# Top-k attention wave: next heads' score products in TensorE's last three slots, and the last threshold step of each wave on GpSimd, head by head

## The chip, the cores and the metric

The kernel runs on one core of one Trainium2 chip. The metric is device time in microseconds (us): the median of three runs, lower is better. PE is TensorE, DVE is VectorE, ACT is ScalarE, POOL is GpSimd, SP is SyncE, which here only issues DMAs.

## The reference

Two transformer layers on x of 2 sequences x 1024 tokens x 512. Layer 0 is causal attention with grouped heads (32 query heads, 8 key heads, 16 wide) and a dense product with per-token LoRA experts. Layer 1 is an attention in which each query row keeps only the 128 keys with the largest draft score, followed by a feed-forward whose weights are 4-bit codes times block scales. Only layer 1's attention is touched here:

```python
draft = jnp.einsum('bhqd,bhkd->bhqk', qr, kr)
...
draft = draft + jnp.where(causal_future, neg, jnp.asarray(0.0, dtype))
num_remain = max(min(Sq, MIN_REMAIN), Sq - int(Sq * MASK_OUT))
_, draft_indices = jax.lax.top_k(draft, num_remain)
mask = jnp.full((B, H, Sq, Sq), neg, dtype)
...
mask = mask.at[b_idx, h_idx, s_idx, draft_indices].set(0.0)
mask = jnp.where(causal_future[None, None, :, :], neg, mask)
scores = jnp.einsum('bhqd,bhkd->bhqk', qr, kr) / np.sqrt(HD).astype(np.float32) + mask
attn = jax.nn.softmax(scores, axis=-1)
out = jnp.einsum('bhqk,bhkd->bhqd', attn, v)
```

`num_remain` is 128, since max(min(1024, 128), 1024 - 921) = 128.

## The kernel before

Layer 1's attention works in 32 **waves**. A wave w is one pair of query heads (r = 0, 1) of one sequence; its draft scores are 2 x 8 tiles, tile j being 128 query rows by 128(j+1) keys. For tiles j = 1 to 7 (14 in all, `TESTED`) the kernel finds, for each row, a threshold that lets 128 keys through. It guesses one, and corrects it in rounds: ACT counts how many scores lie above the probe (`sign`, L777 to L781, seven tiles of a head, one after another), and POOL moves the ends of a bracket and sets a new probe by interpolation (`bracket`, L829 to L856, a chain of 13 tiny instructions). The fourth count is split: ACT counts head 0, DVE counts head 1 (`count4`, L1022). After it DVE itself computes the last bracket of both heads at once (L1033 to L1059), interleaved with the row maxima that TensorE turns (`parts`). Then comes the **window** (`window`, L934 to L952): DVE tests each of the 14 tiles once more (L943), TensorE writes the scores with all above the probe pushed away into a PSUM slot (`below`, L669 to L674), DVE takes the eight largest that are left (L951). `choose` picks the exact threshold, `select` is a fallback behind a branch, `mask` (L1068) writes 0 or a large negative number, and `store_scores` (L919) copies the raw scores of wave w+2 from PSUM to S; masks and stores alternate.

All engines run **turns**, one per wave. In turn w DVE does count4, window, masks of wave w and the stores of wave w+2. ACT does the exponentials of wave w-1 and the 49 signs of wave w+1, two behind each exponential: sign m stands in slot m // 2. POOL does the brackets of wave w+1. TensorE walks through 20 **slots** i = 0 to 19. In slot i it multiplies probabilities by values (`values(i)`, L719), writes the transposed scores of slot i+2 (`scores`, L696 to L703), in slots 4 to 12 the 14 products of the window (`below`), in slots 3, 7, 14 and at the end `rows(p)` (L728), the transposed output that DVE's `normalise(p)` (L926, L930) waits for, and the draft scores of wave w+2 (`stored_scores`, L652, L655), products 0 to 3 in slot 17, 4 to 7 in slot 18, 8 to 11 in slot 19, and 12 to 15 in slots 0 and 1 of the next turn. The score slots in PSUM are two, so product n waits until DVE has stored n-2. Each engine works in the order of its code; `values(i)` waits for exponential i, `normalise(0)` stands directly ahead of the window, `normalise(3)` inside count4.

Sign 14 opens the second round of head 0; it waits for `t_ready_1`, which POOL increments behind the first bracket of that head. The first sign of a wave waits for `t_ready_1` too, from the copy of the guesses at the head of POOL's `wave` (L881 to L893). TensorE, ACT and DVE run turns 2 to 29 as a loop of four turns, so that they jump back between turns 5 and 6, 9 and 10, and so on; POOL runs its waves as a loop of two and jumps between an odd wave and the next.

Of the kernel before, what the change touches and what calls it, by code (L numbers as in the profile page):

```python
# [93 lines left out]
def kernel_program(nc, poly, x, wqkv0, wo0, wup, gate_lora, expert_bias, lora_b, wqkv1, wo1,  # L94
# [10 lines left out]
    with ctx:  # L105
# [397 lines left out]
        STORES_AT = {NSTEP - 3: range(0, 4), NSTEP - 2: range(4, 8), NSTEP - 1: range(8, 12)}  # L503
        LATE_STORES_AT = {0: range(12, 14), 1: range(14, NTILE)}
# [6 lines left out]
        def pair_buffers(c):  # L511
# [20 lines left out]
            for e in "pv":  # L532
# [3 lines left out]
            for n in ["counted", "reached", "theta", "minus", "excess"]:  # L536
                b[n] = sb(c, n, [P, 2, NB])
# [107 lines left out]
        def pair_tensor(pe, b):  # L645
# [212 lines left out]
        def pair_gpsimd(pool, b):  # L858

            g = nc.gpsimd  # L860
            credit(pool, 1, "t_ready", "t4_ready")
            g.memset(b["minus"][:, :, :], -1.0)
            for j in range(1, NB):
# [16 lines left out]
            def wave(w, k):  # L880
# [11 lines left out]
                for r in range(2):  # L892
                    pool.sem_inc(sem("t_ready_1"), 1)  # L893
                for rnd in range(3):
                    for r in range(2):
                        pool.wait_ge(sem("signed_1"), CREDIT + w * SIGNS + rnd * NTEST + (r + 1) * (NB - 1))
                        stand_alone(pool)
                        g.tensor_tensor(b["probe", k][:, r, 1, 1:NB], b["excess"][:, r, 1:NB], b["cnt", k][:, r, 1:NB],  # L898
                                        ALU.subtract)
                        pool.drain()  # L900
                        bracket(pool, b, k, slice(r, r + 1))
# [5 lines left out]
            with pool.Fori(0, WAVES // 2) as t:  # L907
                for k in range(2):
                    wave(t * 2 + k, k)

        def pair_vector(v, b):
# [102 lines left out]
            def count4(w, k, between):  # L1014

                v.wait_ge(sem("t4_ready_1"), CREDIT + w * 2 + 2)
                for j in range(1, NB):
                    if j % 3 == 1 and j > 1:
                        v.drain()
                    if j == 4:  # L1020
                        between()
# [3 lines left out]
                v.drain()  # L1025
# [843 lines left out]
```

## Time and profile before

| what | value |
|---|---|
| median of three runs | 4334.63 us (4329.17 to 4338.93) |
| profiled execution | 4340.44 us, of which span 4338.9 us |
| busy over the span | PE 3356.3, DVE 2766.7, ACT 2114.4, POOL 1897.1 us |
| turns 1 to 29 of layer 1's attention | from 1478.2 to 3475.2 us of the span |
| the chain that ended last, by engine | issue 29%, POOL's sequencer 16%, PE 15%, POOL 6%, DVE 6% |

A turn is counted here from the start of DVE's first count in count4. Rows of the timeline give the start in us from the span's start, the duration in us, engine, line, operation, output and inputs; in brackets stands how long the engine was idle before it and what released it. "issue" means that nothing in the profile explains the idle time. Rows of a view by windows give the stretch, its length, then for PE, weight loads, DVE, ACT and POOL the busy time in us (and instructions), then the granted TensorE clock as a share of full speed, the DMA share and GB/s. Rows of idle time give the releaser, us in total and how many times.

### The profile page before, as it was taken

What the parts mean: (1) busy time and instruction counts of PE and PEld (TensorE: products, weight loads), DVE (VectorE), ACT (ScalarE), POOL (GpSimd) and SP (SyncE); (2) the same over time, 40 slices, a digit from 0 to 9 for tenths busy, and PEclk for the clock granted to TensorE, in tenths of its full rate; (3) what the DMA queues carried; (4) which work ended last, traced back from release to release, by engine and by line L of the source; (5) the groups of instructions that cost most, each with busy time, mean ns of one, the idle gap of its engine ahead of it and who ended that gap; (6) DMA issues with size and microseconds to landing.
All of it is one profiled execution on the core that took longest, in us unless ns stands there. A gap on an engine that the chain in (4) does not pass through costs nothing.

```text
span 4338.9 us, 75651 instructions
## 1 busy us (share of the span) xinstructions
PE 3356.3 (77%) x20024; PEld 1488.1 (34%) x20241; DVE 2766.7 (64%) x6637; ACT 2114.4 (49%) x4642; POOL 1897.1 (44%) x4116
## 2 busy tenths in 40 slices
PE   6878999998765567676676777767677778899998
PEld 3433333333332223233332333333233333334443
DVE  4656666663365878778787787878778783860001
ACT  0103444444114878677776777777777751000000
POOL 7777777777873434343443434343343420000000
PEclk8778999999876678678776777777777777999999
DMA  3234232221232000000000000000000003010003
GB/s 84 64 71 69 52 60 52 49 50 48 72 83 64 9 20 17 15 19 12 21 11 20 11 20 17 15 19 12 20 11 20 12 5 107 29 42 0 0 0 87
DMA packets 296046, 150.70 MB, mean 35 GB/s; under 512 B 235072, under 2 KB 256576, under 8 KB 295520
## 3 DMA queue, kind: packets, MB, share of 16 engines
q1 hardware_dynamic: 288352, 122.91, 13.2%
q0 software_dynamic: 7168, 22.03, 1.8%
q8 instruction: 177, 2.90, 0.3%
q14 instruction: 349, 2.86, 0.2%
HBM read 102.12 MB, written 41.94 MB: 33 GB/s over the span
## 4 chain that ended last, share of the span: by engine, by line
issue 29%; POOLq 16%; PE 15%; POOL 6%; DVE 6%; DVEq 2%; DMA 1%; SPq 1%; ACT 0%; ACTq 0%
POOLq L852 7%; PE banks L1613 5%; PE banks L1624 4%; PE banks L1535 2%; PE banks L267 2%; POOL pmove L839 2%; POOLq L840 1%; POOL pgap L848 1%; POOLq L847 1%; POOLq L845 1%; DVE w_down L1666 1%; DVE down_above L1660 1%; POOLq L856 1%; POOL pflag L836 1%; POOLq L854 1%
## 5 line engine op out<-in xcount | busy, mean ns | idle before, releaser
L779 ACT ACTIVATE junk<-S,probe 128x256 bf16<-128x256 f32 (+6 forms) x1568 | 1277.8, 821 | 119.8 <-POOLq L893 85.9
L652 PE MATMUL banks<-K,Q 128*128 128x512 bf16 (+3 forms) x1348 | 506.4, 420 | 471.6 <-DVE y L943 240.3
L919 DVE TENSOR_SCALAR_CACHE_REDUCE S<-banks 128x640 f32<-128x640 f32 (+7 forms) x512 | 381.9, 753 | 147.4 <-PE banks L655 147.1
L898 POOL TENSOR_TENSOR probe<-excess,cnt 128x7 f32<-128x7 f32 x192 | 39.1, 203 | 958.5 <-ACT junk L779 957.6
L1363 ACT ACTIVATE gPT<-banks 128x1024 f32<-128x1024 f32 x320 | 299.4, 936 | 301.8 <-PE banks L1281 190.7
L788 ACT ACTIVATE PT<-banks 128x512 f32<-128x512 f32 (+1 forms) x640 | 347.6, 543 | 194.4 <-PE banks L703 185.0
L1613 PE MATMUL banks<-ffn_x,w_gu 128*128 128x512 f32 x896 | 397.4, 603 | 45.0 <-DVE h L1679 32.8
L943 DVE TENSOR_SCALAR_CACHE_REDUCE y<-S,probe 128x256 bf16<-128x256 f32 (+6 forms) x448 | 393.7, 879 | 48.5 <-issue 2.7
L719 PE MATMUL banks<-PT,V 128*32 128x128 f32 x4608 | 317.9, 322 | 94.1 <-ACT PT L788 68.8
L951 DVE MAX8 top<-banks 128x8 f32<-128x256 f32 (+6 forms) x448 | 371.6, 830 | 27.5 <-issue 16.9
L652 PEld LDWEIGHTS banks<-K,Q 128*128 128x128 bf16 x1472 | 154.3, 115 | 665.7 <-DVE y L943 267.5
L1406 DVE TENSOR_REDUCE gmax<-banks 128x1 f32<-128x512 f32 (+3 forms) x432 | 280.0, 669 | 145.6 <-PE banks L1252 90.0
L1068 DVE TENSOR_SCALAR M<-S,theta 128x640 bf16<-128x640 f32 (+7 forms) x512 | 259.6, 517 | 93.3 <-issue 92.0
L851 POOL TENSOR_TENSOR pgap<-pgap,minus 128x7 f32<-128x7 f32 x192 | 301.7, 1571 | 27.3
L779 ACT ACTIVATION_READ_ACCUMULATOR junk<-S,probe 128x1 f32 x1568 | 302.6, 193 | 0.0
L703 PE MATMUL banks<-identb,M 128*128 128x128 bf16 x2304 | 278.2, 248 | 6.9 <-issue 6.9
L655 PE MATMUL banks<-causalb,identb 128*128 128x128 bf16 x960 | 254.4, 268 | 27.0 <-DVE S L919 19.2
L697 PE MATMUL banks<-Q,K 128*128 128x512 bf16 (+1 forms) x640 | 273.3, 427 | 0.0
L696 PE MATMUL banks<-NM,ones 3*128 3x512 bf16 (+1 forms) x640 | 270.8, 423 | 2.0 <-DVE M L1068 2.0
L1613 PEld LDWEIGHTS banks<-ffn_x,w_gu 128*128 128x128 f32 x896 | 170.6, 193 | 271.1 <-issue 219.2
L1249 PE MATMUL banks<-gK,gQ 128*128 128x512 bf16 (+3 forms) x706 | 219.3, 340 | 49.7 <-DVE gmax L1406 29.6
L658 PE MATMUL banks<-y,far_below 128*128 128x512 bf16 (+3 forms) x673 | 250.0, 375 | 1.6
(219 smaller groups left out, 5948.1 us busy)
## 6 DMA issues: line engine op xcount, KB each, us to landing
gQ<-qkT SPq DMA_DIRECT2D x128, 128.0 KB, 4.1
Q<-qkT SPq DMA_DIRECT2D x256, 64.0 KB, 2.1
qkT<-parts SPq DMA_DIRECT2D x96, 160.0 KB, 2.4
o<-attended SPq DMA_DIRECT2D x32, 256.0 KB, 3.1
K<-qkT SPq DMA_DIRECT2D x256, 32.0 KB, 2.0
gate_up_weights<-dq_res POOLq DMA_DIRECT2D x32, 224.0 KB, 2.4
w_gu<-gate_up_weights SPq DMA_DIRECT2D x14, 512.0 KB, 7.9
xin<-in_x SPq DMA_DIRECT2D x16, 256.0 KB, 2.8
```

Of the source, the lines that this page charges most:

```text
L652: mm = nc.tensor.matmul(ps[:, lo:hi], b["Q", k][:, r, j * P:(j + 1) * P], b["K", k][:, lo:hi], start=True, stop=not (diagonal or lacking i ...
L719: mm = nc.tensor.matmul(PAIR_OT[32 * g:32 * g + 32, :], b["V", k % 2][:, c, :], b["PT", slot(s)][:, r, at:at + P], start=(c == 0), stop=(c ...
L779: nc.scalar.activation(b["junk", (m + k) % 2][:, 0:width(j)], b["S", k % 2][:, r, x:x + width(j)], ACT.Sign, bias=b["probe", k % 2][:, r, ...
L788: nc.scalar.activation(b["PT", slot(s)][:, :, 0:wide], score_T(s)[:, :, 0:wide], ACT.Exp).then_inc(sem("p_ready_1"), 1)
L851: tt(gap[:, :, 1, :], gap[:, :, 1, :], b["minus"][:, rs, 1:NB], ALU.pow)
L852: pool.drain()
L919: dve.tensor_scalar(b["S", k % 2][:, r, x:x + width(j)], score_ps(n)[:, 0:width(j)], 1.0, None, ALU.mult, ALU.max, accum_out=b["max", k % ...
L943: dve.tensor_scalar(b["y", n % 3][:, 0:width(j)], b["S", k % 2][:, r, SCOL[j]:SCOL[j] + width(j)], b["probe", k % 2][:, r, 0, j:j + 1], No ...
L951: dve.max(b["top"][:, r, j, 0:WINDOW], score_ps(q)[:, 0:width(j)]).then_inc(sem("s_used_1"), 1)
L1363: nc.scalar.activation(b["PT", slot(s)][:, :, 0:wide], score_banks(s).rearrange("p a (h q) -> p (a h) q", h=2)[:, :, 0:wide], ACT.Exp).the ...
L1406: dve.tensor_reduce(dst, src, AX.X, ALU.max).then_inc(sem("max_done_0"), 1)
L1613: mm = nc.tensor.matmul(banks[:, 2 * u + m % 2, :], b["w"][:, u, c, m * P:(m + 1) * P], b["x", k][:, c, :], start=(c == 0), stop=(c == KC ...
```

## The change

Four things change.

1. TensorE's products of wave w+2 all stand in slots 17, 18 and 19 (0 to 3, 4 to 9, 10 to 15); none is left for the next turn.
2. DVE's bracket behind count4 is gone. The four instructions on `parts` are spread over the count; `normalise(3)` and the increment of `parts_ready_h` follow the fifth count instead of preceding the fourth. DVE increments a new semaphore `counted_1`.
3. POOL computes the last bracket as it does the others, one head at a time: that of head 0 when ACT has counted it, that of head 1 behind `counted_1`, each followed by an increment of `t5_ready_1`. The window waits for the first ahead of tile 0 and for the second ahead of tile 7. POOL does both ahead of the first bracket of wave w+1.
4. The guesses of wave w+1 (`set_up`) are copied ahead of these two brackets, and POOL's loop runs one pair of waves less, with the last two waves written out.

```diff
-        STORES_AT = {NSTEP - 3: range(0, 4), NSTEP - 2: range(4, 8), NSTEP - 1: range(8, 12)}
-        LATE_STORES_AT = {0: range(12, 14), 1: range(14, NTILE)}
+        STORES_AT = {NSTEP - 3: range(0, 4), NSTEP - 2: range(4, 10), NSTEP - 1: range(10, NTILE)}
...
-                    if before and following and i in LATE_STORES_AT:
-                        for n in LATE_STORES_AT[i]:
-                            stored_scores(n, w + 1, (k + 1) % PAIR_BUFFERS, store_tile(w - 1))
...
+            def above(r, k):
+                g.tensor_tensor(b["probe", k][:, r, 1, 1:NB], b["excess"][:, r, 1:NB], b["cnt", k][:, r, 1:NB],
+                                ALU.subtract)
+                pool.drain()
+                bracket(pool, b, k, slice(r, r + 1))
+
+            def wave(w, k, more):
                 for rnd in range(3):
                     for r in range(2):
...
+                        above(r, k)
...
+                if more:
+                    set_up(w + 1, 1 - k)
+                pool.wait_ge(sem("signed_1"), CREDIT + (w + 1) * SIGNS)
+                stand_alone(pool)
+                above(0, k)
+                pool.sem_inc(sem("t5_ready_1"), 1)
+                pool.wait_ge(sem("counted_1"), CREDIT + w + 1)
+                stand_alone(pool)
+                g.tensor_tensor(b["probe", k][:, 1, 1, 1:NB], b["cnt", k][:, 1, 1:NB], b["target"][:, 1, 1:NB], ALU.subtract)
+                pool.drain()
+                g.tensor_tensor(b["probe", k][:, 1, 1, 1:NB], b["probe", k][:, 1, 1, 1:NB], b["probe", k][:, 1, 1, 1:NB], ALU.add)
+                pool.drain()
+                bracket(pool, b, k, slice(1, 2))
+                pool.sem_inc(sem("t5_ready_1"), 1)
...
-                dve.tensor_copy(b["top"][:, :, 1:NB, WINDOW], b["probe", k % 2][:, :, 0, 1:NB])
                 for n in range(NTEST + 2):
+                    if n in (0, NTEST // 2):
+                        r = n // (NTEST // 2)
+                        v.wait_ge(sem("t5_ready_1"), CREDIT + w * 2 + r + 1)
+                        dve.tensor_copy(b["top"][:, r, 1:NB, WINDOW], b["probe", k % 2][:, r, 0, 1:NB])
                     v.drain()
...
                 for j in range(1, NB):
-                    if j % 3 == 1 and j > 1:
+                    if 1 < j < 5:
                         v.drain()
...
-                tt(b["probe", k][:, 0, 1, 1:NB], b["excess"][:, 0, 1:NB], b["cnt", k][:, 0, 1:NB], ALU.subtract)
...
-                tt(probe[:, :, 0, :], probe[:, :, 0, :], gap[:, :, 0, :], ALU.subtract)
-                v.drain()
+                    if j == 5:
+                        between()
+                        v.drain().then_inc(sem("parts_ready_h"), 1)
+                v.drain().then_inc(sem("counted_1"), 1)
```

Two places of the program show what moved. The first is TensorE between product 11 and the second slot of the next turn; L652 and L655 are the draft products, L719 `values`, L696 to L703 `scores`, L728 `rows(3)`. Before:

```order
L666 REGISTER_ALU
L652 MATMUL banks<-K1,Q1 128x512
L652 MATMUL banks<-K1,Q1 128x256
L655 MATMUL banks<-causalb,identb 128x128
L725 REGISTER_ALU
L728 MATMUL banks<-identf,OT1 128x128
L714 ISA
L715 REGISTER_ALU
L719 MATMUL banks<-PT0,V1 32x128 x4
L691 REGISTER_ALU
L696 MATMUL banks<-NM1,ones 128x512
L697 MATMUL banks<-Q3,K3 128x512
L703 MATMUL banks<-identb,M 128x128 x4
L666 REGISTER_ALU
L652 MATMUL banks<-K1,Q1 128x512
L652 MATMUL banks<-K1,Q1 128x384
L655 MATMUL banks<-causalb,identb 128x128
```

Now, at the end of the same turn (the lines are numbered one lower):

```order
L665 REGISTER_ALU
L651 MATMUL banks<-K1,Q1 128x512 x2
L654 MATMUL banks<-causalb,identb 128x128
L724 REGISTER_ALU
L727 MATMUL banks<-identf,OT1 128x128
L713 ISA
L714 REGISTER_ALU
L718 MATMUL banks<-PT0,V1 32x128 x4
L690 REGISTER_ALU
L695 MATMUL banks<-NM1,ones 128x512
L696 MATMUL banks<-Q3,K3 128x512
L702 MATMUL banks<-identb,M 128x128 x4
```

The 128x896 and 128x1024 products (512 + 384 and 512 + 512 columns) have moved ahead of `rows(3)`; behind it only `values` and `scores` stand.

The second place is GpSimd at the end of an odd wave in its loop, from the last probe of the third round to the branch back. Before, the branch (L907) and the next wave's guesses followed at once, and then its first bracket. Now:

```order
L851 TENSOR_TENSOR probe<-probe,pgap 128x7
L878 ISA
L884 ISA [waits started,mask_ready_1]
L884 COPY probe<-guess 128x2x8
...
L893 TENSOR_TENSOR probe<-excess,cnt 128x7 [waits started,signed_1]
...
L916 TENSOR_TENSOR probe<-cnt,target 128x7 [waits started,counted_1]
L918 TENSOR_TENSOR probe<-probe 128x7
...
L851 TENSOR_TENSOR probe<-probe,pgap 128x7
L924 REGISTER_ALU
L924 COMPARE_AND_BRANCH
```

Two brackets, the second of them behind `counted_1`, stand between the guesses and the branch; the first bracket of the next wave comes behind both and the branch.

## Rows read from the trace of the kernel before
**Rows 1.** Windows: turns 1 to 29 together, then 13, 14, 15 and 16.

```profile
1478.25:3475.17 1996.92, 1410.44 (x10473) 627.08 (x10617) 1575.58 (x4293) 1487.15 (x3597) 806.55 (x2581) 0.75 0.07 16
2300.58:2374.43 73.85, 50.51 (x373) 22.35 (x372) 54.46 (x151) 53.33 (x130) 28.43 (x93) 0.72 0.07 16
2374.43:2442.74 68.31, 47.35 (x345) 20.93 (x351) 54.33 (x149) 48.81 (x120) 27.25 (x86) 0.75 0.08 17
2442.74:2509.43 66.69, 48.95 (x378) 22.07 (x381) 54.25 (x151) 52.17 (x125) 27.73 (x89) 0.77 0.07 16
2509.43:2578.80 69.37, 49.54 (x345) 21.48 (x351) 54.43 (x151) 51.17 (x125) 28.47 (x89) 0.71 0.07 17
```

**Rows 2.** Timeline of DVE in turn 13: bracket after count4, normalise(0), first test.

```profile
2307.34 0.17 DVE L1033 TENSOR_TENSOR probe<-excess,cnt 128x7 f32<-128x7 f32 x1 [0.27 <-issue]
...
2310.77 0.18 DVE L926 RECIPROCAL rs<-banks 128x4 f32<-128x4 f32 x1 [0.15 <-issue]
...
2311.51 0.48 DVE L943 TENSOR_SCALAR_CACHE_REDUCE y<-S,probe 128x256 bf16<-128x256 f32 x1
```

**Rows 3.** Source L919, idle before the last stores, turns 13 to 16 in this order.

```profile
  PE banks L655: 6.4, 2
...
  PE banks L655: 2.0, 2
...
  PE banks L655: 0.7, 1
...
  PE banks L655: 5.0, 2
```

**Rows 4.** Timeline of PE, turn 14: after the jump, slot 0's end, first window product.

```profile
2362.20 0.65 PE L719 MATMUL banks<-PT,V 128*32 128x128 f32 x8 [3.68 <-issue]
...
2365.45 0.39 PE L703 MATMUL banks<-identb,M 128*128 128x128 bf16 x2 [1.31 <-issue]
...
2386.15 0.39 PE L652 MATMUL banks<-K,Q 128*128 128x256 bf16 x1 [7.17 <-DVE y L943]
```

**Rows 5.** Timeline of POOL: starts of two brackets in a row; guesses without, with jump.

```profile
1400.80 0.20 POOL L898 TENSOR_TENSOR probe<-excess,cnt 128x7 f32<-128x7 f32 x1 [0.30 <-issue]
...
1406.69 0.20 POOL L898 TENSOR_TENSOR probe<-excess,cnt 128x7 f32<-128x7 f32 x1 [0.30 <-ACT junk L779]
...
2357.75 0.20 POOL L887 COPY probe<-guess 128x16 f32 x1 [0.43 <-issue]
...
2435.91 0.20 POOL L887 COPY probe<-guess 128x16 f32 x1 [3.76 <-DVE M L1068]
```

**Rows 6.** Timeline of ACT: sign 14 of wave 14; first sign of wave 16.

```profile
2317.24 0.50 ACT L779 ACTIVATE junk<-S,probe 128x256 bf16<-128x256 f32 x1
...
2436.64 0.51 ACT L779 ACTIVATE junk<-S,probe 128x256 bf16<-128x256 f32 x1 [5.42 <-POOLq L893]
```

**Rows 7.** ACT's exponentials 7 to 17 of turn 13 (source L788): idle before them.

```profile
  PE banks L703: 2.9, 3
```

**Rows 8.** Timeline: PE's first store product, turn 13; DVE's first store, turns 13 to 16.

```profile
2344.17 0.31 PE L652 MATMUL banks<-K,Q 128*128 128x128 bf16 x1
...
2346.53 0.29 DVE L919 TENSOR_SCALAR_CACHE_REDUCE S<-banks 128x128 f32<-128x128 f32 x1
...
2420.76 0.29 DVE L919 TENSOR_SCALAR_CACHE_REDUCE S<-banks 128x128 f32<-128x128 f32 x1
...
2488.77 0.29 DVE L919 TENSOR_SCALAR_CACHE_REDUCE S<-banks 128x128 f32<-128x128 f32 x1
...
2553.80 0.29 DVE L919 TENSOR_SCALAR_CACHE_REDUCE S<-banks 128x128 f32<-128x128 f32 x1
```

**Rows 9.** POOL's power: ns min/median/max (source L851); beside a test, beside masks.

```profile
L851 POOL TENSOR_TENSOR pgap<-pgap,minus x192: 1507/1509/2005, 1386.1 to 3530.0; 128x7 f32<-128x7 f32 x192
...
2329.88 1.51 POOL L851 TENSOR_TENSOR pgap<-pgap,minus 128x7 f32<-128x7 f32 x1
...
2354.62 2.00 POOL L851 TENSOR_TENSOR pgap<-pgap,minus 128x7 f32<-128x7 f32 x1
```

More of the change, by code:

```diff
@@ L531, in pair_buffers @@
                 b["PT", n] = sb(c, f"PT{n}", [P, 2, 2 * P])
-            for e in "pv":
+            for e in "p":
                 b[f"{e}flag"] = sb(c, f"{e}flag", [P, 2, 2, NB])
@@ L535, in pair_buffers @@
                 b[f"{e}gap"] = sb(c, f"{e}gap", [P, 2, 2, NB])
-            for n in ["counted", "reached", "theta", "minus", "excess"]:
+            for n in ["counted", "reached", "theta", "minus", "excess", "target"]:
                 b[n] = sb(c, n, [P, 2, NB])
@@ L860, in pair_gpsimd @@
             g = nc.gpsimd
-            credit(pool, 1, "t_ready", "t4_ready")
+            credit(pool, 1, "t_ready", "t4_ready", "t5_ready")
             g.memset(b["minus"][:, :, :], -1.0)
+            g.memset(b["target"][:, :, :], TARGET)
             for j in range(1, NB):
@@ L878, in pair_gpsimd, with set_up @@
             pool.drain()
-            def wave(w, k):
+            def set_up(w, k):
                 pool.wait_ge(sem("mask_ready_1"), CREDIT + (w - 2) * NTILE + 1)
@@ L897, in wave @@
                         stand_alone(pool)
[L898 to L901, printed above, removed]
+                        above(r, k)
                         if rnd < 2:
@@ L905, in wave @@
                             pool.sem_inc(sem("t4_ready_1"), 1)
-            with pool.Fori(0, WAVES // 2) as t:
+                if more:
[12 more added lines that the diff above has]
+                pool.sem_inc(sem("t5_ready_1"), 1)
+            set_up(0, 0)
+            with pool.Fori(0, WAVES // 2 - 1) as t:
                 for k in range(2):
-                    wave(t * 2 + k, k)
+                    wave(t * 2 + k, k, True)
+            for k in range(2):
+                wave(WAVES - 2 + k, k, k == 0)
         def pair_vector(v, b):
@@ L1014, in count4 @@
             def count4(w, k, between):
+                top, rest = b["max", k][:, :, :], b["rest"][:, :, :]
+                part = [b["parts"][:, :, :, n].rearrange("p j r -> p r j") for n in range(3)]
+                v.wait_ge(sem("max_in_psum_1"), CREDIT + 2 * w)
                 v.wait_ge(sem("t4_ready_1"), CREDIT + w * 2 + 2)
                 for j in range(1, NB):
-                    if j % 3 == 1 and j > 1:
+                    if 1 < j < 5:
                         v.drain()
+                    if j == 1:
+                        dve.tensor_scalar(part[0], top, -1.0, None, ALU.mult)
+                    if j == 2:
+                        dve.scalar_tensor_tensor(rest, top, -1.0, part[0], ALU.mult, ALU.subtract)
+                    if j == 3:
+                        dve.tensor_copy(part[1], rest)
                     if j == 4:
-                        between()
+                        dve.tensor_tensor(part[2], rest, part[1], ALU.subtract)
                     dve.tensor_scalar(b["y", j % 3][:, 0:width(j)], b["S", k][:, 1, SCOL[j]:SCOL[j] + width(j)],
@@ L1024, in count4 @@
                                       accum_out=b["cnt", k][:, 1, j:j + 1])
-                v.drain()
-                v.wait_ge(sem("signed_1"), CREDIT + (w + 1) * SIGNS)
-                v.wait_ge(sem("max_in_psum_1"), CREDIT + 2 * w)
-                ts, tt = dve.tensor_scalar, dve.tensor_tensor
-                top, rest = b["max", k][:, :, :], b["rest"][:, :, :]
-                part = [b["parts"][:, :, :, n].rearrange("p j r -> p r j") for n in range(3)]
-                probe, ends, gap = b["probe", k][:, :, :, 1:NB], b["ends", k][:, :, :, :, 1:NB], b["vgap"][:, :, :, 1:NB]
@@ L1038, in count4 @@
-                ts(flag[:, :, 1, :], value, FROZEN, None, ALU.is_lt)
-                for end in range(2):
-                    tt(move[:, :, end], probe, ends[:, :, end], ALU.subtract)
-                dve.scalar_tensor_tensor(rest, top, -1.0, part[0], ALU.mult, ALU.subtract)
-                v.drain()
-                for end in range(2):
-                    tt(move[:, :, end], move[:, :, end], flag[:, :, end:end + 1, :].to_broadcast([P, 2, 2, NB - 1]), ALU.mult)
-                dve.tensor_copy(part[1], rest)
```

21 lines of the change are left out of this document (1 added, 20 removed).

## Prediction

> **What bounds the kernel now.** I read the page first, then the windows of single turns, then the timelines of DVE, TensorE, ACT and GpSimd over one period of four turns. The change touches layer 1's attention alone. Its turns 1 to 29 take 1996.9 us; four turns in a row take 73.85, 68.31, 66.69 and 69.37, and in each DVE is the fullest engine with 54.3 us [rows 1]. So DVE's own chain sets most of a turn, and what matters is what DVE waits for. Three things stand out. First, DVE spends from L1033 to normalise(0) 3.4 us on the bracket [rows 2]. Second, ahead of its last stores it waits 6.4, 2.0, 0.7 and 5.0 us for TensorE [rows 3]. The 6.4 is TensorE's jump back in its loop, which stands between product 11 and products 12 to 15: 3.68 us to the first values, and 1.31 more inside slot 0 [rows 4]. The 5.0 and most of the 2.0 come by another road: GpSimd's jump (3.76 us idle ahead of the guesses, 0.43 without one) [rows 5] holds ACT's first sign for 5.42 us [rows 6], the exponential behind it and so slot 1. Third, TensorE and ACT have slack early in a turn: TensorE waits 7.17 us for the first window test [rows 4].
>
> **DVE's share.** The bracket's 3.4 us go. The four instructions on parts now stand between counts, at about 0.1 each, two more drains cost some 0.15 each, and the window's copy is split: 0.8 in all (an estimate from the spacing of the small instructions between L1033 and normalise(0)). DVE gains 2.6 us ahead of the window, in every turn. The first window test was at 10.9 us of the turn (2311.51 - 2300.58) [rows 1, 2] and would be at 8.3.
>
> **Does the window wait for GpSimd?** A bracket takes 5.9 us from start to start [rows 5]. Head 0's is done long before: it follows the guesses, which stood at 2357.75, 16.7 us ahead of turn 14 [rows 1, 5]. Head 1's starts when the count ends, at 7.4 (6.8 before, at L1033, plus the longer count) [rows 1, 2], needs 5.9 and 0.35 for the doubling, and is ready at 13.7. The window needs it at tile 7, behind seven tests and five maxima; that is about a third of the way from the first test (10.9) to the first store (45.95) [rows 8], so 12 us behind the window's start (an estimate), at 20. Covered, with 6 us to spare. Its cost on this path is nothing.
>
> **What is queued behind GpSimd's new wait.** This is the step that I weigh most. The first bracket of wave w+1, head 0, now stands behind both last brackets of wave w. Without a jump it ends at 13.7 + 5.9 = 19.6, so sign 14 starts at 19.8. Before, it started at 2317.24, 16.7 us into turn 13 [rows 1, 6]. And GpSimd's jump has moved from ahead of the guesses to this very place: behind an odd wave's brackets, 3.3 us more (3.76 - 0.43) [rows 5]. In odd turns sign 14 starts at 23.1. ACT works in order, so exponentials 8 and on, and with them TensorE's slots 8 to 19, go with it. The window's products of head 1 (slots 8 to 12) then come just as DVE asks for them, or in odd turns 3 us late, and slot 17 with store product 0 moves out.
>
> How far? From sign 14 to the first store product it is 26.9 us (2317.24 to 2344.17) [rows 6, 8]. In that stretch ACT waited 2.9 us for TensorE, which waited for DVE's tests [rows 7]. With ACT late and DVE early those waits have no reason, so I take 24.0, and 0.4 for the product itself: DVE's first store starts no earlier than 24.4 after sign 14, at 44.2 in even turns and 47.5 in odd ones. On DVE's own chain it would be 2.6 earlier than now. Now it is at 45.95, 46.33, 46.05 and 44.43 in turns 13 to 16 [rows 1, 8], so DVE alone would give 43.4, 43.7, 43.4 and 41.8. ACT's bound is later everywhere.
>
> **The late stores.** All six late products now come behind product 9 without a jump between. TensorE needs under 1 us for each, less than DVE's mask and store. I take the four waits of rows 3 as gone. What is left of a turn behind the first store: 73.85 - 45.95 - 6.4 = 21.5, 68.31 - 46.33 - 2.0 = 20.0, 66.69 - 46.05 - 0.7 = 19.9, 69.37 - 44.43 - 5.0 = 19.9.
>
> **Where TensorE's jump goes.** It now falls behind its last product, ahead of slots 0 to 3. The last product can start when two stores and a mask are still ahead of DVE, some 2 to 3 us before the turn ends (an estimate). Without a jump, slots 0 to 3 at up to 2.3 us each (slot 0: 2362.20 to 2365.84, less 1.31) [rows 4] end near 7, and rows(0) is there when normalise(0) asks at 7.7: nothing lost, but little to spare. With a jump 5.0 us are added (3.68 + 1.31): normalise(0) and the window are some 3.3 us late in turns 14, 18 and so on. DVE's first store there is at 46.33 - 2.6 + 3.3, about 47; this is later than ACT's 44.2.
>
> **The sum.** Turn 13: 47.5 + 21.5 = 69.0. Turn 14: 47.0 + 20.0 = 67.0. Turn 15: 47.5 + 19.9 = 67.4. Turn 16: 44.2 + 19.9 = 64.1. Together 267.5, or 66.9 a turn, and 1939 for 29 turns against 1996.9 [rows 1]: 58 less. Turn 0 and turn 31 have DVE's 2.6 each and no store; turn 30 ends on ACT's and GpSimd's chain and gives nothing. That is 63 us less. The profiled execution, 4340.4 us with its 4338.9 of span, would be at 4277; the median lies 5.8 under it, so I forecast **4272 us**.
>
> **A rule that speaks against the change.** GpSimd's power takes 1.51 us at the median and 2.00 at most; beside a test it took 1.51, beside masks 2.00 [rows 9]. The Trainium skill's page "SBUF — State Buffer", section "SBUF: two separate sides", says that VectorE, in a two-port mode or with two SBUF inputs, and GpSimd share one pair of ports under an exclusive lock, so that the later one blocks for the whole instruction. By that rule the brackets beside the window could be blocked again and again; the rows agree with it for masks only, and the moved brackets stand beside tests.
>
> **Rivals.**
>
> A, clean gain. ACT catches up because ScalarE has room (49 to 53 us busy of 67 to 74) [rows 1], and TensorE's jump is hidden. Then DVE's chain decides: (43.4 + 21.5) + (43.7 + 20.0) + (43.4 + 19.9) + (41.8 + 19.9) = 253.6, for 29 turns 1839, 158 less, with the ends 163: 4172. Against it: from sign 14 on ACT has a sign or an exponential ready nearly all the time, so there is no room just there.
>
> B, ACT keeps its waits. If the 2.9 us [rows 7] stay, turns 13, 15 and 16 cost 2.9 more and turn 14 has its store at 47.1: 276.3 for four turns, 2003 for 29. The ends give 5 back: 4336, no change. For it: DVE needs longer for head 1's tests than ACT for five slots, so TensorE may meet DVE again in slots 11 and 12.
>
> C, slower: GpSimd is later still. Its two brackets and the next one stand in a row between counted_1 and sign 14; every us on them is a us on three of four turns. If each of some 24 instructions in the two brackets were blocked for the length of the shortest test (0.48 us [rows 2]), sign 14 would be 11.5 later, turns 13, 15 and 16 too, turn 14 by 8.7: 43.2 for four turns, 313 for 29, and 4585. It decides already from 3 us on sign 14 (1.5 a bracket): then the gain is zero. Against it stands the 1.51 beside a test [rows 9]. A longer jump of GpSimd, whose loop body grows by four brackets, would act in the same place in odd turns only.
>
> **How the numbers follow.** My forecast, with its own range 4240 to 4305: 0.50. A, or a half way to it (4172 to 4240): 0.15. B, or a half way to it (4305 to 4337): 0.21. C (over 4343): 0.14. A range of 4205 to 4330 leaves out about 0.2. A measurement tells 0.2%, or 9 us, from no change. Faster by more: 0.50 + 0.15 + 0.12 of B = 0.77. Within: 0.09. Slower: 0.14.
>
> **What the changed profile would show.** L1033 to L1059 gone, and the first test about 8.3 us into a turn, 11 to 12 behind TensorE's jump, where L926 waits for L728. No wait at tile 7 for GpSimd. The first brackets of a wave start at 13.7 or 17 into the turn instead of being done by 6, ACT waits for t_ready ahead of sign 14 for 6 us or more, and no longer 5.4 ahead of the first sign. DVE waits 1 to 3 us ahead of its first store, TensorE then for ACT; the waits of 6.4 and 5.0 ahead of the last stores are gone. Turns near 69, 67, 67 and 64. If sign 14 starts by 17 in every turn, my main cost is wrong and A holds; if ACT still waits for TensorE between exponentials 8 and 17, B; if a bracket beside the window takes over 7.5 us, C.

## The result, and the profile after

The changed kernel takes 4225.83 us at the median of 4 runs (4222.53 to 4231.95), against 4331.90 (4 runs, 4325.81 to 4338.93) for the kernel before: a ratio of 0.9756, with a 95% interval of 0.9737 to 0.9776. The forecast was 4272 with a range of 4205 to 4330. The sign and the range held. The likeliest case's own range, 4240 to 4305, did not: the gain is 106 us where 60 were forecast.

The windows of the changed kernel's turns 1 to 29, then of turns 13, 14, 15 and 16 (length, then busy time of PE, PEld, DVE, ACT, POOL, granted clock, DMA share, GB/s), answer to [rows 1]:

```profile
1470.61:3360.42 1889.81, 1515.81 (x10499) 650.67 (x10613) 1515.13 (x3885) 1473.55 (x3596) 1103.49 (x3422) 0.72 0.07 17
2250.47:2318.40 67.93, 52.89 (x353) 22.68 (x355) 52.51 (x136) 50.65 (x124) 39.62 (x121) 0.68 0.07 17
2318.40:2385.24 66.84, 51.08 (x373) 22.00 (x378) 52.19 (x136) 51.14 (x124) 37.50 (x118) 0.76 0.07 17
2385.24:2451.48 66.24, 53.65 (x364) 22.82 (x367) 52.17 (x136) 50.88 (x124) 37.82 (x116) 0.68 0.07 17
2451.48:2513.68 62.20, 51.31 (x364) 22.16 (x367) 52.12 (x137) 50.84 (x124) 37.75 (x119) 0.75 0.08 18
```

The 29 turns became 107.1 us shorter (1996.92 to 1889.81), and the work around them 10.8. Of these 10.8, 6.7 lie ahead of turn 0, which starts at 1418.27 before and 1411.58 after, in work that the change does not aim at; the start of turn 0 lies between 1405.7 and 1426.6 in the profiled executions of this document. In the 29 turns DVE is busy 60.5 us less (1575.58 to 1515.13), and idle 46.7 less. POOL is busy 297 us more, since it now does the last brackets.

The timeline of POOL from the end of turn 13's count, of the changed kernel. These are head 1's last bracket and, behind the loop's jump, the first bracket of wave 14:

```profile
2257.65 0.20 POOL L916 TENSOR_TENSOR probe<-cnt,target 128x7 f32<-128x7 f32 x1 [5.49 <-DVEq L1060]
...
2261.42 1.51 POOL L847 TENSOR_TENSOR pgap<-pgap,minus 128x7 f32<-128x7 f32 x1
...
2263.42 0.21 POOL L851 TENSOR_TENSOR probe<-probe,pgap 128x7 f32<-128x7 f32 x1
2266.79 0.20 POOL L893 TENSOR_TENSOR probe<-excess,cnt 128x7 f32<-128x7 f32 x1 [3.16 <-issue]
```

The same stretch on DVE, from the first window test to the copy of head 1's probes at tile 7, and ACT's sign 14:

```profile
2258.49 0.48 DVE L966 TENSOR_SCALAR_CACHE_REDUCE y<-S,probe 128x256 bf16<-128x256 f32 x1
...
2268.79 0.15 DVE L960 COPY top<-probe 128x7 f32<-128x7 f32 x1
```

```profile
2272.58 0.51 ACT L775 ACTIVATE junk<-S,probe 128x256 bf16<-128x256 f32 x1 [8.26 <-POOLq L852]
```

DVE starts its window 8.0 us into the turn instead of 10.9 and passes tile 7 at 18.3 without a wait for GpSimd: the bracket it needs there is done at 13.2. ACT is the engine that is held. It stands 8.26 us for `t_ready`, and sign 14 comes 22.1 us into turn 13, where it came at 16.7 [rows 6].

DVE's first stores in turns 13 to 16 (timeline of the changed kernel), answering to [rows 8]:

```profile
2297.18 0.29 DVE L939 TENSOR_SCALAR_CACHE_REDUCE S<-banks 128x128 f32<-128x128 f32 x1
...
2365.65 0.29 DVE L939 TENSOR_SCALAR_CACHE_REDUCE S<-banks 128x128 f32<-128x128 f32 x1
...
2431.84 0.29 DVE L939 TENSOR_SCALAR_CACHE_REDUCE S<-banks 128x128 f32<-128x128 f32 x1
...
2494.03 0.29 DVE L939 TENSOR_SCALAR_CACHE_REDUCE S<-banks 128x128 f32<-128x128 f32 x1 [1.86 <-PE banks L654]
```

They lie 46.7, 47.2, 46.6 and 42.6 us into their turns. The stores themselves no longer wait as they did in [rows 3]. DVE's largest waits in turns 1 to 29, first before the change (engine, line, releaser: us in total, times, longest):

```profile
DVE S L919 <- PE banks L655: 135.8, 102, 5.9
DVE M L1068 <- issue: 89.2, 29, 3.8
DVE rs L926 <- PE banks L728: 40.6, 29, 1.7
```

and after it:

```profile
DVE rs L946 <- PE banks L727: 60.4, 35, 4.6
DVE S L939 <- PE banks L654: 57.4, 38, 2.2
DVE M L1068 <- PE banks L702: 53.0, 19, 3.7
DVE top L974 <- PE banks L657: 49.2, 54, 2.6
DVE M L1068 <- issue: 34.2, 10, 3.9
```

Three things changed. The stores wait 78 us less. The maxima of the window (L974), which waited for TensorE 9.9 us before, wait 49.2 for products that are held behind sign 14 (6.5 in the experiment that starts sign 14 early). L946 waits 20 us more: to the 1.3 us of every turn come 3.2 to 4.6 (22.3 together) at `normalise(0)` in the six turns 6, 10, 14, 18, 22 and 26, those behind TensorE's jump. The wait at the masks (L1068) is the same 89 and 87 us, now partly put down to TensorE. By turns, the maxima wait for TensorE as follows, first in turn 13 and then in turn 16:

```profile
DVE top L974 <- PE banks L657: 3.5, 3, 2.0
...
DVE top L974 <- PE banks L657: 0.2, 1, 0.2
```

This is where the hold on sign 14 reaches DVE: in the window's maxima of head 1 in odd turns, and hardly at all in turn 16. In turn 14 TensorE and DVE show:

```profile
2318.76 0.42 PE L718 MATMUL banks<-PT,V 128*32 128x128 f32 x1 [3.36 <-issue]
2321.77 0.65 PE L718 MATMUL banks<-PT,V 128*32 128x128 f32 x7 [2.60 <-issue]
...
2329.32 0.42 PE L727 MATMUL banks<-identf,OT 128*128 128x128 f32 x1
```

```profile
2329.78 0.18 DVE L946 RECIPROCAL rs<-banks 128x4 f32<-128x4 f32 x1 [4.30 <-PE banks L727]
```

The jump shows as 3.36 us and, three microseconds on and within slot 0, as 2.60 more; before it was 3.68 and 1.31 [rows 4].

### The profile page after: what moved, and what is told of

Same layout as the page of the kernel before. It is cut to its first block, busy times and chain, and to the rows that moved or that the text cites. A ratio compares the mean times of both kernels' runs of the same rounds, so it can differ in the third digit from the quotient of the medians.

```text
span 4221.0 us, 76649 instructions
## 1 busy us (share of the span) xinstructions
PE 3455.1 (82%) x20053; PEld 1509.7 (36%) x20241; DVE 2698.8 (64%) x6189; ACT 2101.2 (50%) x4642; POOL 2225.8 (53%) x5045
## 4 chain that ended last, share of the span: by engine, by line
POOLq 22%; issue 19%; PE 15%; POOL 8%; DVE 6%; DVEq 2%; DMA 2%; SPq 1%; ACT 0%; ACTq 0%
POOLq L848 9%; PE banks L1613 5%; PE banks L1624 5%; POOL pmove L835 3%; POOLq L836 2%; PE banks L1535 2%; POOL pgap L844 2%; PE banks L267 2%; POOLq L843 2%; POOLq L841 2%; POOL pflag L832 2%; POOL pmove L838 2%; POOLq L852 1%; POOLq L850 1%; POOLq L895 1%
## 5 line engine op out<-in xcount | busy, mean ns | idle before, releaser
L651 PE MATMUL banks<-K,Q 128*128 128x512 bf16 (+3 forms) x1377 | 534.8, 432 | 251.0 <-DVE S L939 159.7
L718 PE MATMUL banks<-PT,V 128*32 128x128 f32 x4608 | 346.7, 347 | 164.1 <-ACT PT L784 129.1
L939 DVE TENSOR_SCALAR_CACHE_REDUCE S<-banks 128x640 f32<-128x640 f32 (+7 forms) x512 | 381.4, 752 | 70.2 <-PE banks L654 67.9
L974 DVE MAX8 top<-banks 128x8 f32<-128x256 f32 (+6 forms) x448 | 371.7, 830 | 66.4 <-PE banks L657 50.9
L847 POOL TENSOR_TENSOR pgap<-pgap,minus 128x7 f32<-128x7 f32 x256 | 394.0, 1539 | 36.7 <-issue 0.4
L1068 DVE TENSOR_SCALAR M<-S,theta 128x640 bf16<-128x640 f32 (+7 forms) x512 | 260.4, 518 | 94.9 <-PE banks L702 54.3
L651 PEld LDWEIGHTS banks<-K,Q 128*128 128x128 bf16 x1472 | 145.2, 112 | 478.9 <-DVE S L939 301.3
L702 PE MATMUL banks<-identb,M 128*128 128x128 bf16 x2304 | 297.4, 260 | 0.0
L695 PE MATMUL banks<-NM,ones 3*128 3x512 bf16 (+1 forms) x640 | 289.5, 452 | 4.3 <-DVE M L1068 4.3
L696 PE MATMUL banks<-Q,K 128*128 128x512 bf16 (+1 forms) x640 | 291.2, 455 | 0.0
L654 PE MATMUL banks<-causalb,identb 128*128 128x128 bf16 x960 | 261.5, 276 | 25.4 <-DVE S L939 19.1
L702 PEld LDWEIGHTS banks<-identb,M 128*128 128x128 bf16 x2304 | 224.1, 116 | 100.1 <-issue 58.4
```

What stands on the lines that cost most here:

```text
L651: mm = nc.tensor.matmul(ps[:, lo:hi], b["Q", k][:, r, j * P:(j + 1) * P], b["K", k][:, lo:hi], start=True, stop=not (diagonal or lacking i ...
L702: mm = nc.tensor.matmul(out[:, r, at:at + P], b["M"][:, r, x:x + P], identb[:, :], start=False, stop=(r == 1 and j == 2 * p + 1))
L718: mm = nc.tensor.matmul(PAIR_OT[32 * g:32 * g + 32, :], b["V", k % 2][:, c, :], b["PT", slot(s)][:, r, at:at + P], start=(c == 0), stop=(c ...
L847: tt(gap[:, :, 1, :], gap[:, :, 1, :], b["minus"][:, rs, 1:NB], ALU.pow)
L939: dve.tensor_scalar(b["S", k % 2][:, r, x:x + width(j)], score_ps(n)[:, 0:width(j)], 1.0, None, ALU.mult, ALU.max, accum_out=b["max", k % ...
L974: dve.max(b["top"][:, r, j, 0:WINDOW], score_ps(q)[:, 0:width(j)]).then_inc(sem("s_used_1"), 1)
```

## The experiments

The theory was that of the prediction: stores without a jump between them gain, DVE's bracket gains, and GpSimd's order and jump give a part back through sign 14. Rivals were that one part makes the whole gain, and that the hold on sign 14 costs nothing. Ratios are against the kernel before, timed on the same chip. Versions timed on different chips are better compared by their ratios, since the kernel before took between 4331.90 and 4339.42 us there. "Mean turn" is that of turns 1 to 29, 68.86 before and 65.17 after the change.

### Each part alone

**Bracket moved, products back in the next turn.** On the changed kernel:

```diff
-        STORES_AT = {NSTEP - 3: range(0, 4), NSTEP - 2: range(4, 10), NSTEP - 1: range(10, NTILE)}
+        STORES_AT = {NSTEP - 3: range(0, 4), NSTEP - 2: range(4, 8), NSTEP - 1: range(8, 12)}
+        LATE_STORES_AT = {0: range(12, 14), 1: range(14, NTILE)}
...
+                    if before and following and i in LATE_STORES_AT:
+                        for n in LATE_STORES_AT[i]:
+                            stored_scores(n, w + 1, (k + 1) % PAIR_BUFFERS, store_tile(w - 1))
```

> The changed kernel with one part undone: products 12 to 15 go back to slots 0 and 1 of the next turn; the last brackets stay on GpSimd. Changed kernel 4226 us, before 4332. My theory (two parts that add up, less what GpSimd's queue takes): DVE still has its 2.6 us ahead of the window, ACT is still held at sign 14 until 19 or 22 us into the turn, and the waits ahead of the last stores come back in turns 13, 17, ... (about 6 us) and partly in the others: about 67.4 us a turn, 4290 us (4270 to 4310). Rival, the bracket's move is worth nothing because ACT's delay takes it all: 4325 to 4335. Rival, the late stores are worth nothing: 4226.

Measured: 4277.02 us, ratio 0.9871 (0.9839 to 0.9904), mean turn 66.50. Its turns 13 to 16:

```profile
2267.13:2339.33 72.20, 50.65 (x361) 22.58 (x366) 52.55 (x136) 52.27 (x130) 37.63 (x118) 0.74 0.07 16
2339.33:2403.14 63.81, 49.42 (x361) 22.07 (x366) 52.21 (x135) 49.37 (x120) 37.56 (x118) 0.76 0.08 17
2403.14:2470.19 67.05, 50.96 (x364) 22.75 (x366) 52.48 (x138) 50.77 (x125) 37.33 (x118) 0.75 0.08 17
2470.19:2533.06 62.87, 46.26 (x357) 20.49 (x362) 52.21 (x136) 50.03 (x125) 37.96 (x117) 0.81 0.08 18
```

In turn 13 a wait for TensorE ahead of a last store is back:

```profile
2332.23 1.09 DVE L943 TENSOR_SCALAR_CACHE_REDUCE S<-banks 128x896 f32<-128x896 f32 x1 [5.15 <-PE banks L655]
```

In turn 14 nothing waits for `rows(0)`, and that turn is 3.0 us shorter than the changed kernel's.

**Products moved, bracket left to DVE.** On the kernel before, the same two tables the other way round:

```diff
-        STORES_AT = {NSTEP - 3: range(0, 4), NSTEP - 2: range(4, 8), NSTEP - 1: range(8, 12)}
-        LATE_STORES_AT = {0: range(12, 14), 1: range(14, NTILE)}
+        STORES_AT = {NSTEP - 3: range(0, 4), NSTEP - 2: range(4, 10), NSTEP - 1: range(10, NTILE)}
```

> The kernel before with the first part alone: all products in slots 17 to 19, VectorE still computes the last bracket of both heads. My theory: the waits of 6.4, 2.0, 0.7 and 5.0 us ahead of the last stores go, first stores stay near 46, 46, 46 and 44 us, turn 14 loses about 1 us to TensorE's jump ahead of slots 0 to 3: 66.2 us a turn, 4255 us (4240 to 4275). Rival, the late waits only move into the window or behind slot 0: over 4300. Rival, this part is the whole gain: 4226 or less.

Measured: 4247.94 us, ratio 0.9787 (0.9749 to 0.9825); turns 13 to 16 take 67.6, 66.1, 65.7 and 64.1. The late waits are gone, and behind TensorE's jump `normalise(0)` waits 0.66 us only:

```profile
2347.63 0.18 DVE L922 RECIPROCAL rs<-banks 128x4 f32<-128x4 f32 x1 [0.66 <-PE banks L727]
```

So the products carry most: alone they give 2.1%, the bracket alone 1.3%, both 2.4% instead of 3.4. Some 20 of the 40 us that are missing are TensorE's jump (six turns at 3.4 us, from the experiment that writes out its loop): with products 12 to 15 ahead of it, it falls on slots 0 to 3, where DVE's own bracket hid it. With both parts DVE asks for `rows(0)` before TensorE has it.

### GpSimd's order and its jump

**The first bracket ahead of the wait for the count.** On the changed kernel, GpSimd does wave w+1's first bracket as soon as ACT's six signs are in, ahead of its wait for `counted_1`:

```diff
+            def first(w, k):
+                pool.wait_ge(sem("signed_1"), CREDIT + w * SIGNS + (NB - 1))
+                stand_alone(pool)
+                above(0, k)
+                pool.sem_inc(sem("t_ready_1"), 1)
...
+                        if (rnd, r) == (0, 0):
+                            continue
...
+                if more:
+                    first(w + 1, 1 - k)
                 pool.wait_ge(sem("counted_1"), CREDIT + w + 1)
```

> The changed kernel with one thing moved in GpSimd's order: the first bracket of wave w+1, head 0, stands ahead of the wait for counted_1 instead of behind head 1's last bracket. If GpSimd's queue is what holds ACT at sign 14 (my theory), ACT's waits of 5.5 to 8 us there go, DVE's waits inside the window fall from 3 to 9 us to under 2, the first stores move to about 43.5, 46, 43.5 and 41 us, and a turn takes 63.5: about 4178 us (4160 to 4200). Rival, VectorE's own chain or TensorE's clock sets the turn and ACT's wait is slack: within 10 us of 4226. Rival, head 1's last bracket now comes too late for tile 7 of the window: DVE waits there and the kernel is slower than 4226.

Measured: 4178.73 us, ratio 0.9654 (0.9617 to 0.9691), mean turn 63.71. Its turns 13 to 16:

```profile
2228.62:2292.55 63.93, 49.65 (x354) 21.11 (x356) 52.15 (x135) 50.87 (x124) 37.82 (x120) 0.74 0.08 18
2292.55:2358.37 65.82, 49.89 (x373) 21.50 (x377) 52.14 (x135) 50.99 (x124) 37.29 (x118) 0.79 0.08 17
2358.37:2420.89 62.52, 50.92 (x364) 21.45 (x367) 52.17 (x135) 50.75 (x124) 37.46 (x117) 0.75 0.08 18
2420.89:2483.40 62.51, 50.81 (x364) 21.99 (x367) 52.33 (x137) 51.33 (x124) 38.23 (x119) 0.75 0.08 18
```

ACT no longer waits ahead of sign 14, which starts at 13.7 (at 17.6 in turn 14, behind TensorE's jump). Turns 13 and 15 lose 4.0 and 3.7 us, turn 14 1.0, turn 16 nothing. In turn 16, then, sign 14 was not what held the first store (42.6 into the turn, 42.7 here). DVE's rows there, of this kernel:

```profile
2461.30 0.48 DVE L1079 TENSOR_SCALAR M<-S,theta 128x128 bf16<-128x128 f32 x2 [1.34 <-issue]
2463.59 0.29 DVE L950 TENSOR_SCALAR_CACHE_REDUCE S<-banks 128x128 f32<-128x128 f32 x1 [1.81 <-issue]
```

No other engine is named for these 1.34 and 1.81 us, which stand behind DVE's branch over `select`. The changed kernel has 1.34 and 1.86 in the same two places, put down to TensorE there, although its product 0 is done 0.49 us ahead of the store. So these gaps are taken here as DVE's own.

**GpSimd's loop written out.** Order as in the changed kernel, but no jump:

```diff
-            with pool.Fori(0, WAVES // 2 - 1) as t:
-                for k in range(2):
-                    wave(t * 2 + k, k, True)
+            for w in range(WAVES - 2):
+                wave(w, w % 2, True)
```

> The changed kernel with GpSimd's loop of two waves written out, so that it never jumps back in this stage; nothing else differs. If the jump behind the last brackets costs what I said (3.3 us less one drain's time, in odd turns), sign 14 starts at 19.2 us in odd turns too instead of 22, odd turns end about 2.7 us earlier, 1.4 a turn: 4186 us (4175 to 4200). Rival, the jump is hidden behind other waits: within 8 us of 4226. Rival, fetching a longer instruction stream costs as much as the jump: 4226 or more.

Measured: 4183.06 us, ratio 0.9649 (0.9618 to 0.9681); turns 13 to 16 take 64.7, 65.9, 63.2 and 62.5. Sign 14 starts 19.1 to 19.2 into each of them, and still waits:

```profile
2253.49 0.51 ACT L775 ACTIVATE junk<-S,probe 128x256 bf16<-128x256 f32 x1 [5.29 <-POOLq L852]
```

Taking out the jump alone gives 43 us, the other order 47 (46 and 44 by the ratios), and the two intervals overlap nearly wholly. In these looped kernels, then, a sign 14 at 19.2 costs next to nothing over one at 13.7; one at 22 in every other turn costs over 40 us.

**More work on the same stretch.** On the changed kernel, two more powers on a tile that nothing reads later, ahead of the last increment of `t5_ready_1`:

```diff
+                for _ in range(2):
+                    g.tensor_tensor(b["pgap"][:, 1:2, 1, 1:NB], b["pgap"][:, 1:2, 1, 1:NB], b["minus"][:, 1:2, 1:NB], ALU.pow)
+                    pool.drain()
                 pool.sem_inc(sem("t5_ready_1"), 1)
```

> The changed kernel (4226 us) with two more powers on scratch behind head 1's last bracket on GpSimd, ahead of its signal: 3.3 us more there in every wave, results unchanged. The window should still find head 1's bracket ready (17 us against 20). My theory, GpSimd's queue holds ACT at sign 14 and that sets three turns of four: turns 13 and 15 end 3.3 us later, 16 about 2.5, turn 14 is covered by TensorE's jump for most of it: 2.3 a turn, 4293 us (4275 to 4310). Rival, the wait of ACT is slack: within 10 us of 4226. Rival, the window waits for it at tile 7: over 4320.

Measured: 4321.74 us, ratio 0.997 (0.9953 to 0.9987). That missed: 96 us more than the changed kernel (93 by the ratios, 85 in the 29 turns), where 67 were expected. Two powers and their drains are 3.3 us a wave, and the mean turn grew by 2.93. Sign 14 is at 25.0 in odd and 22.4 in even turns:

```profile
2315.44 0.51 ACT L775 ACTIVATE junk<-S,probe 128x256 bf16<-128x256 f32 x1 [11.19 <-POOLq L852]
```

The first stores lie at 49.6, 47.0, 49.7 and 46.7, 24.2 to 24.7 behind sign 14 in all four turns. Turns 13 and 15 take 2.7 and 3.2 us more than in the changed kernel, turn 16 4.1, and turn 14 nothing (66.7), where DVE's chain behind TensorE's jump is as late as that. The expectation had left turn 16 cheaper. There the maxima, which waited 0.2 us, now wait

```profile
DVE top L977 <- PE banks L657: 4.1, 3, 2.7
```

so that a sign 14 at 19.2 is just covered, and one at 22.4 costs more than the 3.2 us that it is late. The window still has no wait for GpSimd worth the name (0.4 us in the whole run), though head 1's probes are 3.3 us later.

### TensorE's jump, and all jumps

**TensorE's loop written out.** On the changed kernel:

```diff
-            over_turns(pe, turn)
+            for w in range(2):
+                turn(w, w, w > 0, True, True, True)
+            for w in range(2, WAVES - 2):
+                turn(w, w % PAIR_BUFFERS, True, True, True, True)
+            turn(WAVES - 2, 2, True, True, True, False)
+            turn(WAVES - 1, 3, True, True, False, False)
+            turn(WAVES, 0, True, False, False, False)
```

> The changed kernel with TensorE's loop of four turns written out, no jump back; nothing else differs. If that jump is what makes the window late in turns 6, 10, 14, ... (3.3 to 4.6 us at normalise(0)), those turns start their window at 8 us instead of 11 to 12. Their first store then goes from 46 or 47 to 43.5, the others stay: 3 us in one turn of four, 22 us in all: 4204 us (4195 to 4215). Rival, these turns are bound by ACT anyway and nothing is gained: 4226. Rival, the longer stream of TensorE's instructions costs fetches: over 4230.

Measured: 4214.56 us, ratio 0.9713 (0.9687 to 0.9738); turns 13 to 16 take 67.8, 63.4, 65.9 and 62.3. Only turn 14 moved, by 3.4 us; its first test is at 8.0 like the others. There are six such turns, so 6 x 3.4 = 20 us were to be had. By the ratios (0.9756 and 0.9713) it is 19 us where 22 were expected, with intervals that just touch; the medians, set beside 4331.90 and 4336.27 for the kernel before, differ by 11. The 29 turns of the profiled execution are 16 shorter, and its stretch ahead of turn 0, which the edit leaves alone, is 15 longer.

**Both remedies.** The first bracket ahead, and TensorE's loop written out.

> e3_first_ahead (4179 us) with TensorE's loop written out too. ACT is not held there, so the turn behind TensorE's jump (65.8 us against 62.5 to 64) should come down to the others: 3.3 us in one turn of four, 24 us: 4155 us (4145 to 4168). Rival, ACT or TensorE's clock catches it: 4170 to 4180.

Measured: 4164.97 us, ratio 0.9599 (0.9575 to 0.9623); turns 63.7, 62.9, 63.0, 62.9. By the ratios (0.9654 and 0.9599) TensorE's part gives the 24 us that were expected, give or take some 20; the medians differ by 14, and the 29 turns of the profiled executions by 18.

**All four loops written out, first bracket ahead.** On the kernel with the first bracket ahead, with GpSimd's loop written out as above:

```diff
-            with eng.Fori(0, (WAVES - 4) // 4) as t:
-                for k in range(4):
-                    turn(t * 4 + (k + 2), (k + 2) % 4, True, True, True, True)
+            for w in range(2, WAVES - 2):
+                turn(w, w % 4, True, True, True, True)
```

> e3_first_ahead (4179 us) with the loops of all four engines written out. Over e7 it takes away DVE's and ACT's own jumps (1.4 us idle ahead of count4 in one turn of four) and GpSimd's, which is hidden by then: 10 us less than e7: 4145 us (4132 to 4160). Rival, straight code pays in fetches what the jumps cost: no better than 4179.

Measured: **4124.86 us, ratio 0.9513 (0.949 to 0.9537)**, mean turn 61.86: the best version, 101 us below the changed kernel (105 by the ratios). It came 20 us below what was expected, and 40 below the version with two remedies. In turns 1 to 29 DVE is idle 15.5 us less for TensorE than there (104.9 after 120.4) and 17.8 less in gaps for which the trace names nobody (93.2 after 111.0). Its largest waits of turns 1 to 29:

```profile
DVE M L1077 <- issue: 69.6, 27, 3.7
DVE S L948 <- PE banks L653: 52.7, 63, 1.6
DVE rs L955 <- PE banks L726: 38.7, 29, 1.7
```

**The changed kernel and the kernel before with all loops written out.** The same edits on each, GpSimd's order unchanged:

> The changed kernel with the loops of all four engines written out, GpSimd's order left as the change has it (e8, 4125 us, had the next wave's first bracket moved ahead too). My theory after e3 and e4: without a jump GpSimd releases sign 14 at 19.2 us of a turn, which puts the first store at about 43.5, where VectorE's own chain puts it anyway; so the order alone costs little once the jump is gone: 4140 us (4125 to 4155). Rival, GpSimd's order costs by itself what e3 gained (47 us): 4170 or more.

> The kernel before with the loops of all four engines written out. By the rows of the trace before, TensorE's jump gives 5.7 us of the wait in turns 13, 17, ..., GpSimd's jump 3.6 in turn 16 and 1.3 in turn 14, VectorE's own jump 1.4 in one of four: 12 us in four turns, 85 us in all: 4250 us (4235 to 4270). Then the change, which moved those jumps around, is still worth 110 us on straight code (e9 against e10). Rival, most of the change's gain was only the jump moved off the stores: e10 within 30 us of e9.

Measured: 4149.32 us, ratio 0.9568 (0.9534 to 0.9602), for the changed kernel and 4249.40 us, ratio 0.98 (0.9765 to 0.9834), for the one before. Between them lie 100 us, between the two with loops 106: what the change brings doesn't rest on where the jumps are. The first bracket ahead is worth 24 us on straight code (4149.32 to 4124.86). There sign 14 of every turn shows what is left of the hold:

```profile
2296.82 0.51 ACT L774 ACTIVATE junk<-S,probe 128x256 bf16<-128x256 f32 x1 [5.39 <-POOLq L851]
```

## Why the prediction was right, and where it was not

**DVE's bracket.** Forecast 2.6 us, first test at 8.3. It is at 8.0 in turn 13, a gain of 2.9.

**The window does not wait for GpSimd.** Right: head 1's probes ready at 13.2 (13.7), tile 7 at 18.3 (20). The cover is 5 us, not 6.

**What is queued behind the new wait.** Right in what is held and nearly in size: sign 14 at 19.2 in even turns (19.8) and at 22.1 and 21.9 in turns 13 and 15 (23.1), since the jump costs 2.6 to 2.8 more there and not 3.3. From sign 14 to the first store it is 24.6 and 24.7 in turns 13 and 15 (24.4). Turn 16 missed: the forecast had ACT as its bound, at 44.2, and the first store came at 42.6, 23.3 behind sign 14. That sign 14 is not what holds it, the experiment with sign 14 at 13.7 shows (42.7); there DVE's own two gaps, 3.2 us together, stand ahead of the store. This is worth 1.6 us in one turn of four. The place was wrong too: the prediction had DVE wait 1 to 3 us ahead of its first store, and in turns 13 and 15 it waits 3.5 and 3.9 us in the window's maxima instead, and not at that store. The 24.4 us are thus in good part DVE's own chain behind these maxima, and hold only where the maxima are late.

**The waits of ACT.** ACT's exponentials 7 to 17 wait for TensorE no more in turn 13, where they waited 2.9 us [rows 7]. That was the branch that separated the forecast from rival B.

**The late stores.** No wait is left ahead of the last stores in turns 13 to 16. Behind the first store the turns have 21.2, 19.6, 19.6 and 19.6 us (21.5, 20.0, 19.9, 19.9); the small wait of 0.3 us at store 8 went as well.

**TensorE's jump.** Right for turn 14 in the main: the first test at 12.1 (11 to 12), 4.1 us behind that of turn 13 where 3.3 were forecast, and the first store at 47.2 (47.0). The stretch inside slot 0 grew from 1.31 to 2.60 us, but slots 1 to 3 were quicker than the 2.3 us taken for each.

**The sum.** Here lies the error. The four turns came to 67.9, 66.8, 66.2 and 62.2, or 263.1 us together, against 267.5 forecast and 278.2 before. What was forecast of them, 10.7 us, is 78 us over 29 turns (10.7 x 29 / 4). The prediction wrote 58, because it scaled four turns on one side (267.5 x 29 / 4 = 1939) and took the measured 1996.9 on the other, although the four turns scaled give 2017 there. These four turns are dearer than the mean in both kernels. After the change they are the dearest of the six fours from turn 5 on (the others take 260.1 to 262.7), and the turns at the ends are shorter: turn 2, with no jump of TensorE ahead of it, takes 63.2, and turn 29, with none of GpSimd, 62.8. The account of the profiled executions, forecast 4277 and measured 4222.5, is then:

- scaling: 17.7 us, by which the four turns overstate the 29 (263.1 x 29 / 4 = 1907.5, measured 1889.8);
- terms of the four turns: 4.4 us in four, 31.9 in 29; turn 16 has 1.9 of it, turns 13 and 15 have 1.1 and 1.2 (GpSimd's shorter jump, an earlier sign 14, and 0.3 behind the first store), turn 14 has 0.2;
- outside the 29 turns: 10.8 us saved where 5.2 were counted, but 6.7 of the 10.8 lie ahead of turn 0 and are no gain of the change that any run here shows.

Together 55. The median missed its forecast by 46 only, because the profiled execution stood 5.8 us above its median before and 3.3 below it after.

**The rivals.** A, that ACT catches up, did not happen: sign 14 waits 171.8 us in the 29 turns, and moving it forward gives 47 us. The time fell into the band between A and the forecast all the same (4172 to 4240), by the three items above: the total is near for reasons other than A's. B is out. C's mechanism is real, and its price was set too low: 3 us on sign 14 were to cost 65 (three turns of four), 22 for each, and 3.3 us did cost 85 in the 29 turns, or 26 for each (96 between the medians). It didn't decide, since the brackets did not grow. GpSimd's power takes 1.51 us beside the window's tests and at the median of all 256, and up to 2.14 beside masks and stores.

The rule on the shared ports, by which GpSimd's brackets might have been blocked beside the window ("SBUF — State Buffer" of the Trainium skill, section "SBUF: two separate sides"), does not show in the bracket at 2257.65: beside tests and maxima it takes 6.0 us from its first instruction to the end of its last, with the doubling, where 5.9 lay between the starts of two brackets without it [rows 5]. The window's tests read one tile of SBUF and its maxima read PSUM, so this says nothing of instructions with two inputs from SBUF.

## What to carry over

When a step moves to another engine, ask what stands behind it in that engine's queue and who waits for that: here the moved brackets were hidden, and the next wave's first one paid, until its wait was taken ahead of them. A gap that looks like slack may be the cover of another gap; two edits that each gain can expose the same jump. And a sum over a repeating pattern needs one base on both sides: scale the difference of the sampled turns, or measure all of them, not one of each.

## What the runs showed of the hardware

**A jump has a price on GpSimd, TensorE and VectorE, and where it stands decides whether it is paid.** GpSimd idles 2.9 us (turn 15) and 3.2 us (turn 13) ahead of the first instruction behind its loop's jump; TensorE 3.36 us and 2.60 more within the next slot; DVE 1.38 ahead of its count in one turn of four. Written out, the gaps of GpSimd and TensorE vanish: in turns 13 to 16 of the versions that have their loop written out, no gap that the trace leaves unexplained is over 0.8 us. One exception is 2.38 us ahead of `rows(0)` in the kernel before with its loops written out, where the version with loops waits for DVE. Nothing that could be seen took their place on these engines, although their programs are many times longer. The Trainium skill, "Runtime: NRT & Kernel Launch", section "Instruction fetch mechanics", says that a taken branch to a place outside the current two pages of instructions forces a fetch before execution goes on, and that crossing pages in order is mostly hidden. The traces agree: 3.16 us ahead of L893 with the jump, 0.24 without. They show the gap and not the fetch.

**Behind a forward branch VectorE stands still as long, and how long varies with where the code lies.** Around DVE's branch over `select` (which these turns skip) 3.2 to 3.9 us pass without work in most turns, and 1.34 in turns 4, 8, 12 and so on of the versions with loops. In the version with all loops written out, turns 13 and 14 show it as

```profile
2255.92 0.48 DVE L1077 TENSOR_SCALAR M<-S,theta 128x128 bf16<-128x128 f32 x2 [3.22 <-issue]
...
2315.92 0.48 DVE L1077 TENSOR_SCALAR M<-S,theta 128x128 bf16<-128x128 f32 x2 [1.25 <-issue]
```

and turns 15 and 16 as 1.23 and 3.47. The turns with the short one take 60.0 and 61.6 us, the others 62.5 and 62.8. That a fetch is what DVE waits for is argued from the likeness to the jumps; the load of the flag that the branch tests stands in the same gap, and no run took the branch or the load away. This gap is also the largest of DVE that remains. In the same way it was not settled how much of the 40 us between the last two steps is DVE's jump, how much ACT's, and how much such a shift of code.

**A gap put down to an engine can be one's own.** Ahead of turn 16's first store the changed kernel names TensorE for 1.86 us. The kernel with an earlier sign 14 has 1.81 in the same place with nobody named, and the store no earlier in the turn.

**TensorE's granted clock fell behind the hold.** In turn 13 of the changed kernel TensorE idles 3.85 us for the exponential behind sign 14. Two stretches of 5 us, the one with this idle time and the next, first of the changed kernel and then the same part of turn 13 with sign 14 early (1.00 is 2.4 GHz, 0.50 is 1.2 GHz):

```profile
2270.47:2275.47 5.00, 1.16 (x10) 0.34 (x11) 4.34 (x10) 2.89 (x8) 3.61 (x12) 0.76 0.00 0
2275.47:2280.47 5.00, 5.00 (x39) 2.69 (x38) 1.98 (x5) 5.00 (x14) 2.80 (x7) 0.56 0.01 3
...
2248.62:2253.62 5.00, 3.14 (x30) 1.49 (x29) 4.66 (x10) 1.72 (x3) 3.88 (x12) 1.00 0.01 2
2253.62:2258.62 5.00, 4.27 (x40) 2.21 (x41) 4.66 (x10) 4.13 (x13) 3.38 (x15) 1.00 0.03 6
```

In turn 16 the clock from 25 to 30 us is 0.86 in the changed kernel and 0.50 with the two powers, behind 4.52 us of idle time. The eight products of `values` behind the idle time of turn 13 take 0.65 us at the low clock, and 0.43 later in the turn at the full one. So a late sign 14 also makes the products behind it slower; this may be why turn 16 paid more than its delay, but no run separates the two.
